# An expert layer behind a recurrent layer: late sends chosen and gated by TensorE, shared products cut in nine, their second layer behind the expert loop

**Profile.** The page is one execution under the profiler, slowest core; times in us unless marked ns, Lnnn a source line. Parts: engine busy times, 40 slices in busy tenths (PEclk is TensorE's granted clock), DMA queues, the critical chain, the costliest instruction groups (busy, mean ns, idle before and its releaser), DMA issues.

```text
span 284.3 us, 4192 instructions
## 1 busy us (share of the span) xinstructions
PE 238.6 (84%) x1379; PEld 173.1 (61%) x1379; DVE 174.3 (61%) x542; ACT 80.8 (28%) x181; POOL 130.8 (46%) x163
## 2 busy tenths in 40 slices
PE   6667997972298569996998999999999999987990
PEld 6333577641143346485786888888888877533880
DVE  4528898889978874702557777644443444258184
ACT  2483563286001331116021111133333311200033
POOL 7007510003777757775446555555655765610000
PEclk9995999999589959999999999999999999997998
DMA  6999999998333322345999999999989332599313
GB/s 210 353 377 372 370 365 418 419 415 338 114 113 115 112 75 105 127 150 161 256 317 334 392 275 381 336 379 308 384 297 299 128 112 74 179 333 344 147 37 111
DMA packets 34615, 72.00 MB, mean 253 GB/s; under 512 B 4576, under 2 KB 24608, under 8 KB 34080
## 3 DMA queue, kind: packets, MB, share of 16 engines
q1 hardware_dynamic: 29024, 55.68, 56.6%
q0 software_dynamic: 5568, 16.03, 15.3%
HBM read 44.89 MB, written 26.80 MB: 252 GB/s over the span
## 4 chain that ended last, share of the span: by engine, by line
PE 54%; DVE 23%; DMA 13%; issue 5%; ACT 3%; POOL 1%; SPq 0%; ACTq 0%; POOLq 0%; DVEq 0%
PE bank L906 9%; PE bank L880 8%; DMA early<-x_slots 6%; PE bank L699 6%; PE bank L902 5%; PE bank L890 5%; PE bank L747 4%; PE bank L923 4%; DVE stats L1024 4%; PE bank L734 4%; PE bank L707 3%; DMA y_rows<-zbuf,token_i 3%; PE bank L989 2%; DMA w_all<-y_rows 2%; PE bank L961 2%
## 5 line engine op out<-in xcount | busy, mean ns | idle before, releaser
L538 POOL DMA_INDIRECT y_rows<-zbuf,token_i x66 | 64.7, 980 | 49.5 <-DVE zbuf L1348 37.3
L517 POOL DMA_INDIRECT x_slots<-rows,slot_i x48 | 47.9, 997 | 47.8 <-DVE slot_i L1177 33.8
L1348 DVE COPY zbuf<-bank 128x256 f32<-128x256 f32 x66 | 25.0, 420 | 48.8 <-PE bank L906 47.8
L655 ACT ACTIVATE sgu_sb<-bank 128x256 f32<-128x256 f32 x33 | 12.7, 385 | 87.8 <-PE bank L890 87.8
L747 PE MATMUL bank<-x2nT,sgu_sb 128*128 128x512 f32 (+1 forms) x48 | 24.6, 659 | 10.9 <-DVE nt L1283 10.7
L880 PE MATMUL bank<-work,w_all 128*128 128x128 f32 x256 | 32.0, 276 | 1.8 <-DVE work L1332 1.8
L906 PE MATMUL bank<-w_all,sgu_sb 128*128 128x256 f32 x128 | 33.0, 395 | 0.0
L880 PEld LDWEIGHTS bank<-work,w_all 128*128 128x128 f32 x256 | 30.3, 192 | 2.3 <-issue 2.2
L1332 DVE COPY work<-bank 128x512 f32<-128x512 f32 x33 | 22.4, 684 | 13.3 <-PE bank L923 13.3
L906 PEld LDWEIGHTS bank<-w_all,sgu_sb 128*128 128x128 f32 x128 | 22.7, 189 | 8.9 <-issue 6.6
L747 PEld LDWEIGHTS bank<-x2nT,sgu_sb 128*128 128x128 f32 (+1 forms) x48 | 9.4, 205 | 22.7 <-DVE nt L1283 11.5
(11 more groups left out here) (208 smaller groups left out, 368.3 us busy)
## 6 DMA issues: line engine op xcount, KB each, us to landing
w_all<-pairs SPq DMA_DIRECT2D x32, 752.0 KB, 9.7
x_slots<-hidT SPq DMA_DIRECT2D x8, 1152.0 KB, 12.5
early<-x_slots SPq DMA_DIRECT2D x64, 144.0 KB, 6.6
w_all<-y_rows SPq DMA_DIRECT2D x4, 1024.0 KB, 5.8
w_all<-y_rows SPq DMA_DIRECT2D x4, 512.0 KB, 8.7
y_rows<-zbuf,token_i POOLq DMA_INDIRECT x66, 5.4
x_sb<-x SPq DMA_DIRECT2D x4, 256.0 KB, 3.5
out<-work SPq DMA_DIRECT2D x4, 256.0 KB, 2.1
```

The lines of the kernel that those rows point to most:

```text
L517: pool.indirect_dma_start(x_slots, bass.IndirectOffsetOnAxis(ap=slot_i[:, c, k:k + 1], axis=0), rows[:, c, :], None).then_inc(sent_first[u ...
L538: pool.indirect_dma_start(y_rows, bass.IndirectOffsetOnAxis(ap=token_i[:, s % 32:s % 32 + 1].bitcast(U32), axis=0), yS[:, s % 8, :], None) ...
L1348: dve.tensor_copy(yS[:, s % 8, :], y_b[s % 4][:, 0:C]).then_inc(y_done, 1)
```

**Timings so far.**

| quantity | value |
|---|---|
| time, median of 3 (lowest to highest) | 289.27 us (289.11 to 290.72) |
| profiled execution: its own time, its span | 286.02 us, 284.3 us |
| mean granted clock of PE | 0.947 of full |
| busy PE, DVE, POOL, ACT | 238.6, 174.3, 130.8, 80.8 us |
| DMA moved | 72.00 MB, 253 GB/s mean |

**Task.**

```python
x = x + layernorm(recurrent(layernorm(x), W_act, W_val, W_rec))
t = layernorm(x).reshape(1024, 256)                 # what follows is the expert layer
topk_w, topk_idx = top_k(softmax(t @ gate_w.T), 6)
topk_w = topk_w / sum(topk_w)
h = silu(einsum('th,eih->tei', t, experts_w1))      # 64 experts, inner width 176
routed = sum over the six chosen experts of topk_w * (h @ experts_w2.T)
g, u = split(t @ shared_gate_up.T)                  # shared expert, inner width 352
shared = silu(g) * u @ shared_down.T
x = x + layernorm(routed + shared)
```

**Patch.**

- The late sends. The first list has 22 of the 24 sends of chunks 0 to 3; the second has the other 26, ordered by choice from 5 down, and POOL waits between some of them for updates of PE. An expert's rows are fetched once those sends are done that can hold them (8 of the second list for expert 0, 10, 12, then 16, 20 from expert 6, all from expert 10). `rare` counts tokens that this leaves out; the kernel's general path takes such inputs.
- The shared expert. Its first layer is nine products (three of 512 tokens, six of 256), placed elsewhere; its second layer moves behind the loop and adds into the banks of the last sum. ACT writes zeros to `work` in place of the copies of the second layer.
- The loop. Steps 2 to 5 are single; the spare blocks stand 12 experts earlier; PE waits before step 0 for less.
- The last sum. Choices 5 and 4 are fetched as soon as no later expert can add to them; DVE sums choices 5, 3 and 2, PE 4, 1 and 0; the keep-warm products there are gone.
- Smaller: chunk order in `product_z`, one addition from POOL to DVE, `choose(1)` and `place(1)` ahead of the statistics of the last unit.

```diff
-    X0 = E - 8
+    X0 = E - 20
...
+        BY_PE = (4, 1, 0)
...
+        EARLY = (E - 11, E - 7)
+        def complete(k):
+            return position(EARLY[TOPK - 1 - k] if k >= 4 else E - 1 - k)
...
-        QUADS = (2, 26)
+        FIRST = tuple((k, c) for k in range(TOPK)[::-1] for c in UNIT[0])[0:TOPK * TB - 2]
+        SECOND = (*((k, c) for u in (1, 2) for k in (5, 4, 3) for c in UNIT[u]),
+                  *((2, c) for u in (2, 1) for c in UNIT[u]), *((1, c) for c in range(TB, NT)),
+                  *((0, c) for c in range(TB - 2, NT)))
+        WITHOUT = (10, 6)
+        assert len(FIRST) + len(SECOND) == TOPK * NT
+        def sends_for(e):
+            if e < WITHOUT[1]:
+                return (8, 10, 12, 16)[min(e, 3)]
+            return 20 if e < WITHOUT[0] else len(SECOND)
+        def product_at(n):
+            half = T // 2
+            return ((0, T), (T, half), (T + half, half))[n // 3]
...
+        QUADS = (6, 26)
...
+            def rows_sent(e):
+                for p in range(3):
+                    sp.wait_ge(sent_second[p], 16 * len(range(p, sends_for(e), 3)))
             for p in range(3):
-                sp.wait_ge(sent_first[0][p], 16 * TOPK * TB // 3)
-                sp.wait_ge(sent_first[1][p], 16 * TOPK * 2 // 3)
+                sp.wait_ge(sent_first[p], 16 * len(range(p, len(FIRST), 3)))
             for s in range(8):
-                if s < TOPK:
-                    for p in range(2):
-                        sp.wait_ge(sent[TOPK - 1 - s][p], 16)
+                rows_sent(s)
...
+                sp.wait_ge(token_done, position(s) // 2 + 1)
+                if s + 8 <= WITHOUT[0]:
+                    rows_sent(s + 8)
...
+            def landed(first, last):
+                for s in range(first, last + 1):
+                    sp.wait_ge(scat[s % 8], scattered(s))
+            landed(complete(5) - 7, complete(5))
+            sp.dma_start(ya[5], yr[:, 5]).then_inc(ya_in[5], 16)
+            landed(complete(5) + 1, complete(4))
+            sp.dma_start(ya[4], yr[:, 4]).then_inc(ya_in[4], 16)
...
-            for s in range(NB - TOPK - 8, NB - TOPK):
-                sp.wait_ge(scat[s % 8], scattered(s))
-            for k in range(TOPK)[::-1]:
-                s = NB - 1 - k
-                sp.wait_ge(scat[s % 8], scattered(s))
-                if k >= 2:
-                    sp.dma_start(ya[k], yr[:, k]).then_inc(ya_in[k], 16)
+            landed(complete(4) + 1, complete(3))
+            sp.dma_start(ya[3], yr[:, 3]).then_inc(ya_in[3], 16)
+            landed(complete(3) + 1, NB - 1)
+            sp.dma_start(ya[2], yr[:, 2]).then_inc(ya_in[2], 16)
...
-            def send(u):
-                pool.wait_ge(slot_done, u + 1)
-                wide = len(UNIT[u])
-                for n in range(TOPK * wide):
-                    k, c = TOPK - 1 - n // wide, UNIT[u][n % wide]
-                    if n >= 3 and u < 2:
-                        pool.wait_ge(sent_first[u][n % 3], 16 * (n // 3))
-                    if n >= 3 and u == 2:
-                        pool.wait_ge(sent[TOPK - 1 - (n - 3) // 2][(n - 3) % 2], 16)
-                    pool.indirect_dma_start(x_slots, bass.IndirectOffsetOnAxis(
-                        ap=slot_i[:, c, k:k + 1], axis=0), rows[:, c, :], None
-                        ).then_inc(sent_first[u][n % 3] if u < 2 else sent[k][n % 2], 16)
...
-            send(0)
-            send(1)
-            send(2)
+            pool.wait_ge(slot_done, 1)
+            for n, (k, c) in enumerate(FIRST):
+                if n == 14:
+                    pool.wait_ge(v_ps, 4)
+                elif n == 19:
+                    pool.wait_ge(x2T_ps, 4)
+                elif n == 21:
+                    pool.wait_ge(rank_ps, 2)
+                if n >= 3:
+                    pool.wait_ge(sent_first[n % 3], 16 * (n // 3))
+                send(k, c).then_inc(sent_first[n % 3], 16)
+            pool.wait_ge(slot_done, 2)
+            for n, (k, c) in enumerate(SECOND):
+                if n == 6:
+                    pool.wait_ge(rank_ps, 3)
+                    pool.wait_ge(slot_done, 3)
+                elif n == 13:
+                    pool.wait_ge(tx_ps, 1)
+                elif n == 16:
+                    pool.wait_ge(h_ps, 1)
+                elif n == 18:
+                    pool.wait_ge(tx_ps, 2)
+                elif n == 22:
+                    pool.wait_ge(y_ps, 1)
+                    pool.wait_ge(tx_ps, 3)
+                elif n == 24:
+                    pool.wait_ge(y_ps, 2)
+                    pool.wait_ge(tx_ps, 4)
+                if n >= 3:
+                    pool.wait_ge(sent_second[n % 3], 16 * (n // 3))
+                send(k, c).then_inc(sent_second[n % 3], 16)
...
-            first_rsqrt(1, TB)
             for k in range(KC):
                 act.wait_ge(xnT_ps, k + 1)
                 act.activation(xnT[:, k, 0, 1:T + 1], bank[k][:], ACT.Copy).then_inc(xnT_act, 1)
+            first_rsqrt(1, TB)
...
-            gate_silu(0)
+            for n in range(3):
+                gate_silu(n)
...
-            gate_silu(1)
-            gate_silu(2)
-            gate_silu(3)
-            copy_down(0)
-            gate_silu(4)
-            gate_silu(5)
-            for k in range(1, 4):
-                copy_down(k)
+            for n in range(3, 9):
+                gate_silu(n)
...
+                if 4 <= t < 4 + NT:
+                    act.activation(work[:, t - 4, :], zeros[:], ACT.Copy).then_inc(work_zero, 1)
...
             def product_z(b):
                 for m in range(2):
-                    for k in range(2 * KC):
-                        late = k // KC
-                        mm = pe.matmul(bank[4 + 2 * b + m][:], wact_sb[:, k, m, :], xnT[:, k % KC, b, late:late + T],
-                                       start=(k == 0), stop=(k == 2 * KC - 1))
+                    for k in range(KC):
+                        if m == 0 and b == 0:
+                            pe.wait_ge(xnT_act, k + 1)
+                        elif m == 0:
+                            pe.wait_ge((xnT_dve, xnT_act)[k], (1, 3)[k])
+                        for late in range(2):
+                            mm = pe.matmul(bank[4 + 2 * b + m][:], wact_sb[:, KC * late + k, m, :],
+                                           xnT[:, k, b, late:late + T], start=(k == 0 and late == 0),
+                                           stop=(k == KC - 1 and late == 1))
                     mm.then_inc(z_ps, 1)
...
-            pe.wait_ge(xnT_act, 2)
             product_z(0)
...
+            keep_warm(bank[3], 1)
...
-            pe.wait_ge(scan_mid, 1)
             pe.wait_ge(r_th, 4)
             gate_up(1)
+            pe.wait_ge(rank_read, 1)
+            pe.wait_ge(scan_mid, 1)
+            gate_up(2)
             pe.wait_ge(kv_done, 2)
             pe.wait_ge(z_th, 4)
             product_v(2)
             product_v(3)
-            gate_up(2)
+            pe.wait_ge(gu_mul, 3)
+            keep_warm(bank[1], 7)
...
-            keep_warm(bank[7], 2)
+            gate_up(3)
+            rank(1)
+            gate_up(4)
+            gate_up(5)
             pe.wait_ge(norm_dve, 12)
             pe.wait_ge(norm_act, 12)
             turn_unit(2)
-            pe.wait_ge(rank_read, 1)
-            rank(1)
             pe.wait_ge(x2T_dve, 3)
             pe.wait_ge(x2T_act, 3)
             logits(2)
+            gate_up(6)
             pe.wait_ge(rank_read, 2)
             rank(2)
-            gate_up(3)
+            gate_up(7)
+            pe.wait_ge(lg_copy, 3)
+            gate_up(8)
             counts()
-            pe.wait_ge(w_in["sda"], 16)
-            pe.wait_ge(w_in["sdb"], 16)
-            pe.wait_ge(gu_mul, 3)
-            down(0)
-            gate_up(4)
-            gate_up(5)
-            pe.wait_ge(lg_copy, 3)
-            down(1)
-            pe.wait_ge(gu_mul, 6)
-            pe.wait_ge(dn_cp, 1)
-            down(2)
-            pe.wait_ge(dn_cp, 2)
-            down(3)
...
             pe.wait_ge(rank_read, 3)
-            pe.wait_ge(count_read, 1)
-            pe.wait_ge(dn_cp, 4)
             turn_rows(0)
+            pe.wait_ge(gu_mul, 9)
             main(0)
             rest(0)
+            pe.wait_ge(count_read, 1)
             turn_rows(1)
             main(1)
             rest(1)
             output(0)
             turn_rows(2)
-            turn_rows(3)
             output(1)
+            for t in range(2, QUADS[0]):
+                turn_rows(t + 1)
+                main(t)
+                rest(t)
+                if t > 2:
+                    output(t - 1)
+            turn_rows(QUADS[0] + 1)
+            output(QUADS[0] - 1)
...
+            def add_shared(c):
+                for j, (_, rows) in enumerate(SC):
+                    w = sda_sb[:, j, :] if j < 2 else sdb_sb[:]
+                    pe.matmul(in_sum(c), hidT[0:rows, j, P * c:P * c + P], w, start=(j == 0 and c % 2 == 0), stop=False)
             def add_rows(k, c, rows):
```

(120 more changed lines are left out.)

38 lines of the change are left out of this document (16 added, 22 removed).

**Outcome.** New time over old: 0.9716, so faster.

The changed kernel takes 280.27 us (median of 10 runs, 277.51 to 282.73) against 289.19 us (10 runs, 285.40 to 291.18): the ratio is 0.9716, with a 95% interval of 0.9653 to 0.9779. The profiled execution took 280.99 us, its span is 279.3 us, its mean granted clock 0.932.

The account below looks back on a forecast made before the run. Three stages were taken to decide the time: PE's downs before the expert loop, the sends up to main(6), and the wait for the first sum behind the loop. 2 + 0.5 + 6.5 = 9 us off 289.3 gives 280.3, range 276.0 to 286.0.

Parts of the forecast that it names:

- its term for the tail: Behind the loop: shared second layer runs in the wait for the scatters; first sum at 262.8 against 269.3, 6.5 us less.
- its term for the start of the loop: Loop starts on 30 sends instead of all downs; main(6) near 150.5 against 152.4, 2 us gained.
- choice 4 and the first pair: Last sum on PE, after the shared products: choice 4 adds 3.5 us, the first pair of chunks 1.8.
- 3 MB of fetches for the end: Behind the loop: two of six fetches already done, so the other 3 MB should land in time.
- The front and the loop: Ahead of the tail: 2 us from the loop's earlier start and about 0.5 from the kernel's start.
- Start of the loop: First pair of experts at about 119, second pair near 129.5; the first pair is 9 us early.
- The chain of sends: Ten late sends wait for PE, itself waiting for rows; last send issued near 139, landed 141, rows in by 144.
- main(5) comes near 146, and main(6) near 150.5 against 152.4: Loop steps after the last send's rows arrive by 144: 2 us gained at main(6).
- a way to the slower side: Send chain runs longer at PE's halved clock after idling; main(6) at 161 or later, total 291; slower: chance 0.06.
- The front, 0.5 us forecast: Kernel start: the first product needs only one half of the columns, gaining about 0.5 us.

**Why the prediction came out right, and where its steps missed.**

The kernel went from 289.19 to 280.27 us, by 3.1% at the medians (ratio 0.9716, interval 0.9653 to 0.9779); forecast were 280.3 and a range of 276.0 to 286.0. The main cause is the end of the kernel: there 6.35 to 6.9 us are won, of 8.9 at the medians. With the last sum of the change alone, put into the kernel before, the time fell from 289.46 to 284.22 us. That the forecast meets the median to 0.1 us is luck; its term for the tail was right, and its term for the start of the loop was reached in another way than it says.

Here main(t) is the start of the first layer of loop step t.

**The tail: 6.5 us forecast, 6.35 to 6.9 found.** The forecast was that PE, which in the kernel before waited, ran five keep-warm products for 6.2 us and only then summed, would instead do the shared expert's second layer in that wait, and that the first sum would follow the last scatter 6.5 us sooner. From the start of the last scatter to the first sum the kernel before took 20.35 and 20.93 us in two executions, the changed one 14.0. The second layer took 10.6 us (the forecast wrote 10.7; its own rate, 7.80 us for 36 records, gives 10.4 for 48), and choice 4 and the first pair 5.2 (forecast 5.3). The forecast left 3 MB of fetches for the end; it is four of six fetches of 1 MB, so 4 MB, and PE did not wait for them. With the two early fetches moved back behind the loop, that stretch was 16.9 us: they bring 2.9. The remaining 3.5 to 4.0 come from the warm products taken out and the new split of the choices; which of the two it is was not tried. Moving the second layer into the wait is not itself the gain there: with the last sum changed and the second layer left ahead of the loop the stretch was 14.95 and 14.97 us in two traces, with PE idle for 9.03 and 8.95 of it. At the end the move is worth 0.95 us and a full clock behind the wait; sixteen records of the sum took 3.62 us at a granted clock of 1.00 with it and 6.68 at 0.55 without.

**The front and the loop: 2.5 us forecast together, about 2 found, but not where it said.** Four traces with the old sends and loop have their last scatter at 249.0, 252.4, 250.5 and 252.7, two with the new ones at 250.3 and 248.2: the means differ by 1.9 us. That is an estimate, since executions of one kernel differ by as much.

- Start of the loop. Forecast: first pair at about 119, as it needs 30 sends and no second layer; second pair near 129.5. Measured: the first layer of the first pair starts at 117.6 against 130.3 before, that of the second at 125.55. Right for the first, 4 us too late for the second.
- The chain of sends. Forecast: ten late sends wait for PE, which waits for rows, so that the last send goes out at 139 and its rows are in by 144. Measured: 136.9 and about 143. Right in kind, though thirteen of the 26 late sends, not ten, stand behind a wait for PE's loop steps. Between these sends GpSimd idled 0.95, 0.44, 1.74 and 3.38 us in place of 0.30, 5.3 us in all. Here lies what the change gave away: without any wait of the sends for PE the kernel took 274.01 us, 6.3 less.
- The step that failed is "main(5) comes near 146, and main(6) near 150.5 against 152.4". Measured: 149.6 and 155.8, and 147.2 and 153.75 in a second trace of the same sends and loop. The forecast gave 2 us from the arrival of the rows to main(5) and 4.5 from there to main(6); the traces have 6.5 and 6.2 (5.5 and 6.5 in the second). For the first of the two, PE does the transposition for step 5 ahead of the first layer of step 4, so already step 4 waited, 2.02 and 0.97 us, for rows whose send was the last. From main(4) to main(5) it is 3.6 us of work where PE did not wait before it; here it took 6.1, as PE ran at the half clock behind the wait (granted 0.71 and 0.61 in the stretches of 5 us from 140; the first layer of step 4 took 1.91 us for eight records, against 1.06 at full clock). The forecast had named that clock only as a way to the slower side. The second, 6.2 us, is plain work: the granted clock from 149.6 to 155.8 was 1.00, and the same 6.2 us stood there when every row had been sent before the loop began.
- So main(6) gained nothing. In the four traces with the old sends and loop it starts at 152.4, 155.9, 153.95 and 156.2, in the two with the new ones at 155.8 and 153.75: the means are 154.6 and 154.8.
- What took its place was not in the sum: main(6) is not the same point in both kernels. With single steps up to 5 the outputs of steps 4 and 5 are done before it. From main(6) to the last scatter it was 96.45 to 96.6 us in the four old traces and 94.5 in both new ones, 2.05 less. That the two outputs are the reason is read from the order of the program (two steps' outputs take about 3 us in a quad, and 2.05 remain of them); it was not tried alone.
- The front, 0.5 us forecast: the first product started 1.35 us earlier (9.59 against 10.94) and the first scan ended at 41.45 against 43.89, which is 2.4, but the first unit's slots came only 1.5 us earlier than in the same trace of before. With the tail and the front change alone the kernel took 283.5 us against 284.2 for the tail alone, which is within the scatter, and in the trace of it a late input transfer had undone part of the edit. How much of the front reaches the end stays open; whatever does is contained in main(6) above.

So the sum was right because 2.5 us that were to be won by main(6), and were not, stand against 2.05 us of work that the forecast had not seen move ahead of main(6).

**What bounds the early start.** With the sends free of PE but every row fetch held until all sends were done, the kernel took 294.37 us against 274.01: 20.4 us. The first layer of the first pair started 19.8 us later, and the loop made up 1.4 of it by main(6), so a delay at the start of the loop is paid nearly in full. That is not the gain over the kernel before, which held its first rows for fewer sends and started the first pair at 130.3, where the held kernel started it at 138.8. In the held kernel the granted clock was 0.50 in each stretch of 5 us from 115 to 150, and DVE's search for spare blocks, which the change placed between the first two steps, held the second step for 2.4 us. The price of the waits, 6.3 us, is what the change could still have had. The page "TensorE: Matmul & The Clock Gate" of the Trainium skill, Part 1 on the clock gate, says that the hardware lowers PE's clock to 1.2 GHz when it has been idle and returns it once it is busy; by that rule a wait costs more than its length, and these traces agree: behind the waits for step 5's rows, 3.0 us in sum, the step from main(4) to main(5) took 6.1 us in place of the 3.6 that it took without the sends' waits.

**What to carry to other kernels.**

Ask of every wait on the way of a chain of transfers what it protects: here the last thirteen sends stood behind waits for an engine that itself waited for the rows of earlier sends, and taking the waits out gave 6.3 us, as much as the whole tail. Work that can stand anywhere (a second layer into banks that are summed anyway) can stand in a wait at the end in place of warm-up products; the sum behind it then ran at a granted clock of 1.00 in place of 0.55. Start the loop as early as its rows allow, for of 19.8 us of delay it made up 1.4. And fetches whose data are complete early should leave before the queue of the last ones. A milestone such as "main(6)" can be compared between kernels only if the same work lies on both sides of it: here 2.05 us of output work had moved across it.

**What the runs showed of the hardware.**

- Executions of one kernel spread by 2%: 285.4 to 291.2 us, with 249.0 and 252.4 for the last scatter. One place where two such traces part is the first scan: the granted clock from 44 to 50 us was 1.00 in the first trace of the unchanged kernel and 0.72 in the second, where PE had been busy for only 2.79 of the 6 us ahead of it (3.96 in the first); the first unit's slots followed at 66.6 and 68.2, which is 1.7 of the 3.4 us by which the last scatters differ. That busy time alone does not decide it: in the changed kernel with its two early fetches put back PE was busy 2.79 of the same 6 us too, and the clock behind was 1.00. What does stays open.
- PE's clock stayed at 0.50 (1.2 GHz) through the stretch from 145 to 150 us in which PE was busy 4.64 of 5 us, after it had waited 26.84 us; its products there took 2.05 us for eight records, in place of 1.06.
- Where nothing else holds them, indirect sends of 128 rows start every 1.26 us on GpSimd (0.96 busy, 0.30 to the next), with up to three under way, and land about 2.5 us after their start (median of the 48 in the kernel before).
- PE idle for 9.03 us at the end, without warm products, then ran sixteen records in 6.68 us (granted clock 0.55 from 261.6 to 268.3) in place of 3.62; with this end, its early fetches included, the kernel was all the same 5.2 us faster than with ten and five warm products, which held PE for 8.75 and about 6 us.
